# A four-layer graph network on one core: the count lookup moves from the second GIN pass into the first relational pass, and the start is put in another order

### Which function is being tuned?

```python
def _rgcn_conv(x, W, root, bias, src, dst, etype):
    R, N = (W.shape[0], x.shape[0])
    xW = jnp.einsum('ni,rio->rno', x, W)
    msgs = xW[etype, src]
    seg = etype * N + dst
    agg = jax.ops.segment_sum(msgs, seg, num_segments=R * N)
    cnt = jax.ops.segment_sum(jnp.ones_like(seg, dtype=x.dtype), seg, num_segments=R * N)
    agg = agg / jnp.maximum(cnt, 1.0)[:, None]
    agg = agg.reshape(R, N, -1).sum(axis=0)
    return agg + x @ root + bias
```

### What was edited?

The lookup of the counts goes from GIN2 to RGCN1, where it is done for the chunk whose weights are being made. It now ends in the reciprocal of the count. The node step pieces of GIN2 are placed a little differently around the link products. In RGCN1 a fetch of edge types, a one-hot split, eight small products and a read-back come ahead of the weights of every eight columns. The accumulator half that holds the counts is cleared at the start of RGCN2 and no longer at the start of RGCN1.

At the start, the lists of edges are loaded behind the node features and by the sync queue, the folded vectors are evaluated ahead of the window checks, the node products begin ahead of the product that spreads the bases, the accumulator is cleared by GpSimd and not by VectorE, the list of types is written later, and the first two index lists are fetched before the wait for the stored lists.

```diff
@@ sync: loads @@
-            sp.dma_start(stage[0][0:QP, :].bitcast(I32), et64_q).then_inc(head_loaded, 16)
             for k in range(4):
                 cols = slice(XT[k] * P, XT[k + 1] * P)
                 sp.dma_start(X[:, cols], xT[:, cols]).then_inc(x_loaded[k], 16)
+            for dst, src in ((stage[0][0:QP, :].bitcast(I32), et64_q), (dst_i, dst_pt), (src_i[:], src_pt), (et64_i[:], et64_pt)):
+                sp.dma_start(dst, src).then_inc(edges_loaded, 16)
@@ sync: turn of RGCN1 @@
                         sp.dma_start(idx[k][:], rows[:, bass.ds(T * (2 * G) + k * G, G)]).then_inc(idx_ready[k], 16)
+                        if p == RGCN1:
+                            for g in (2 * k, 2 * k + 1):
+                                load_types(T, g, t)
@@ sync: first turn of GAT @@
                             sp.wait_ge(emptied, off)
-                            sp.sem_inc(waited, 1)
+                            for half in range(2):
+                                sp.wait_ge(s["chunk_done", half], t)
+                                sp.sem_inc(waited, 1)
+                                sp.dma_start(idx[half][:], rows[:, bass.ds(T * (2 * G) + half * G, G)]).then_inc(idx_ready[half], 16)
                             sp.wait_ge(lists_out, 16 * 3)
@@ GpSimd @@
+            pool.memset(acc[:].rearrange("p a n -> p (a n)"), 0.0).then_inc(acc_zeroed, 1)
             pool.wait_ge(x_copied, 16)
-            pool.wait_ge(head_loaded, 16 * 6)
+            pool.wait_ge(head_loaded, 16 * 5)
@@ TensorE @@
-            pe.wait_ge(v0, V0["diagw"])
-            pe.matmul(bank[2][:, 0:3 * QP], ones[0:QP, :], spread_q, start=True, stop=True).then_inc(t0, 1)
             for k in range(4):
+                if k == 1:
+                    pe.wait_ge(v0, V0["diagw"])
+                    pe.matmul(bank[2][:, 0:3 * QP], ones[0:QP, :], spread_q, start=True, stop=True).then_inc(t0, 1)
...
+                        if p == RGCN1:
+                            pick(T, 2 * k, t)
+                            pick(T, 2 * k + 1, t)
                         pe.wait_ge(s["weights_ready", k], t + 1)
...
                         at("end", 1)
-                        pick(T, 0, u)
                         linked(T, (1,))
@@ VectorE @@
             tick0(vec.tensor_reduce(bq[:], dq, AX.X, ALU.min), "qmin")
+            dve.wait_ge(t0, T0["vv"])
+            tick0(vec.tensor_copy(vv[:], bank[0][:, 0:3]), "vv")
...
-            vec.memset(acc[:].rearrange("p a n -> p (a n)"), 0.0).then_inc(acc_zeroed, 1)
...
                 if p == RGCN1:
-                    pre(vec.tensor_scalar(w_edge[:], w_edge[:], 1.0, None, ALU.max))
-                    pre(vec.reciprocal(w_edge[:], w_edge[:]))
+                    pre(vec.memset(w_edge[:], 0.0))
+                if p == RGCN2:
                     pre(vec.memset(acc[:, 1, :], 0.0))
...
                     vec.tensor_tensor(tmp, own, bank[PICK_BANK][:, 0:GH * W].rearrange("p (g w) -> p g w", g=GH),
                                       ALU.mult).then_inc(pick_taken, 1)
+                    dve.wait_ge(pick_taken, taken)
+                    step(vec.tensor_reduce(found, tmp, AX.X, ALU.add))
+                    step(vec.tensor_scalar(share, found, 1.0, None, ALU.max))
+                    step(vec.reciprocal(share, share))
+                    step(vec.scalar_tensor_tensor(share, found, 1.0, share, ALU.min, ALU.mult))
                     cols = bass.ds(T * (2 * G) + g * GH, GH)
+                    step(vec.tensor_tensor(ex[:, g // 2, g % 2 * GH:(g % 2 + 1) * GH], w_edge[:, cols], share, ALU.add))
+                    step(vec.tensor_tensor(w_edge[:, cols], w_edge[:, cols], share, ALU.add))
...
+                        if p == RGCN1:
+                            split_types(2 * k, t)
+                            for j in range(2):
+                                step(vec.tensor_tensor(gat_hot[j], iota_8, over_8(rel[:, half_cols(T, k, j)]), ALU.is_equal))
+                            settle()
+                            dve.sem_inc(waited, 1)
+                            for j in range(2):
+                                take_pick(T, 2 * k + j, t, gat_hot[j])
+                                if j == 0:
+                                    split_types(2 * k + 1, t)
+                                ins = vec.tensor_tensor(wo[k][:, 0, j * 8:(j + 1) * 8, :], gat_hot[j],
+                                                        over_8(ex[:, k, j * 8:(j + 1) * 8]), ALU.mult)
+                            ins.then_inc(s["weights_ready", k], 1)
```

More of the change, by code:

```diff
@@ L300, in build @@
         edge_terms = [bank[4][:, k * G * 3:(k + 1) * G * 3].rearrange("p (g n) -> p g n", n=3) for k in range(2)]
+        PICK_BANK = 6
         gat_hot = [oh[:, j * 8:(j + 1) * 8, :] for j in range(2)]
@@ L536, in build @@
         V0 = {n: k + 1 for k, n in enumerate(
-            ["iota", "pidx", "ident", "ones", "kind1", "kind2", "set1", "set2", "set3", "set4", "iota_p", "in_set_p", "zero_p", "pad", "qmin", "qcl", "qmsk", "qmax", "qspan", "qwide", "twice", "twice_in", "twice_max", "wide0", "wide1", "vv", "v3b", "u2b",
+            ["iota", "pidx", "ident", "ones", "kind1", "kind2", "set1", "set2", "set3", "set4", "iota_p", "in_set_p", "zero_p", "pad", "qmin", "vv", "v3b", "u2b", "qcl", "qmsk", "qmax", "qspan", "qwide", "twice", "twice_in", "twice_max", "wide0", "wide1",
              "diag", "diagw"] + [f"need{j}" for j in range(NT)] +
-            ["spans", "wide", "late", "later", "flag", "far", "keepf", "base_keep", "flag_i", "type_list", "place0", "place1", "c64", "type_hi", "type_left", "type_mid", "type_rest", "type_lo"]
-            + [f"type_term{k}" for k in range(2)] + ["pcol", "node_hi", "node_left", "node_mid", "node_lo", "base_i", "base_f", "rel", "neg1", "neg2", "neg3", "neg4",
+            ["spans", "wide", "late", "later", "flag", "far", "keepf", "base_keep", "flag_i", "place0", "place1", "c64", "type_hi", "type_left", "type_mid", "type_rest", "type_lo"]
+            + [f"type_term{k}" for k in range(2)] + ["pcol", "node_hi", "node_left", "node_mid", "node_lo", "type_list", "base_i", "base_f", "rel", "neg1", "neg2", "neg3", "neg4",
              "off", "R", "eps", "VL", "VLI", "ident_b", "count_row"])}
@@ L566, in _ @@
                 sp.dma_start(dst, src).then_inc(loaded, 16)
-            sp.wait_ge(edges_loaded, 48)
+            sp.wait_ge(edges_loaded, 16 * 4)
             needed, off = sweeping(sp)
+            sp.wait_ge(v0, V0["type_list"])
+            sp.dma_start(type_list.rearrange("o (q e) -> (o q) e", q=QP), type_half).then_inc(lists_out, 16)
             for p in range(6):
@@ L572, in _ @@
                 if p == RGCN1:
-                    sp.wait_ge(rows_made, 1)
+                    sp.wait_ge(rows_made, 2)
                     sp.wait_ge(S[GIN2]["hi_ready"], TAILS_IN_ALL)
@@ L616, in side_turn @@
                             sp.sem_inc(waited, 1)
-                        if first:
-                            sp.wait_ge(s["chunk_done", k], t)
-                        else:
+                        if not first:
                             before = sp.snap(T * (16 * QUAD))
@@ L622, in side_turn @@
                                 sp.wait_ge(landed[k][q], before)
-                        sp.sem_inc(waited, 1)
-                        sp.dma_start(idx[k][:], rows[:, bass.ds(T * (2 * G) + k * G, G)]).then_inc(idx_ready[k], 16)
-                        if not first:
+                            sp.sem_inc(waited, 1)
+                            sp.dma_start(idx[k][:], rows[:, bass.ds(T * (2 * G) + k * G, G)]).then_inc(idx_ready[k], 16)
                             sp.wait_ge(terms_made, sp.snap(T * 2 + (k - 1)))
@@ L642, in load_types @@
                 def load_types(T, g, u):
[L644 to L649, removed]
+                    sp.wait_ge(types_hot, sp.snap(u * 4 + g))
+                    for first in (0, 32):
+                        sp.dma_start(types[first:first + NREL, :],
+                                     et8_flat[0:1, bass.ds(T * (2 * G * P) + g * GH * P, GH * P)].to_broadcast(
+                                         [NREL, GH * P])).then_inc(types_loaded, 16)
                 before_links = NB if p == GIN2 else 0
@@ L683, in gin_turn @@
                         load_parts((3, 4, 5))
[L684 to L689, removed]
+                        load_links(T, (3, 4, 5))
                         return
-                    load_links(T, (0, 1))
-                    load_types(T, 0, u)
-                    load_links(T, (2,))
+                    load_links(T, (0, 1, 2))
                     load_idx(T, 0, 1, r)
[L695 to L703, removed]
+                    load_links(T, (3, 4, 5))
                 own = by_rows(x_rows if p == GAT else table_gin1)
@@ L803, in _ @@
         def _(act):
[L805 to L808, removed]
             act.wait_ge(v0, V0["place1"])
@@ L965, in _ @@
         def _(pe):
-            pe.wait_ge(head_loaded, 16 * 5)
```

(65 more changed lines are left out.)

21 lines of the change are left out of this document (3 added, 18 removed).

### What does the profiler show before the change?

The page is one execution under the profiler, slowest core; times in us unless marked ns, Lnnn a source line. Parts: engine busy times, 40 slices in busy tenths (PEclk is TensorE's granted clock), DMA queues, the critical chain, the costliest instruction groups (busy, mean ns, idle before and its releaser), DMA issues. The chain is left out here.

```text
span 5803.0 us, 76095 instructions
## 1 busy us (share of the span) xinstructions
PE 3464.8 (60%) x22441; PEld 2693.2 (46%) x22442; DVE 2013.1 (35%) x6000; ACT 516.2 (9%) x896; POOL 4049.0 (70%) x4168
## 2 busy tenths in 40 slices
PE   3777776678997788873545555444444444444444
PEld 2444443447887677753343343333333333333333
DVE  4665656663343555651111111211111121122221
ACT  2322233220000000010000000000000000000000
POOL 3767766766775655547777777677777767777776
PEclk9778877778998899985555555555555555555555
DMA  6434434435665566642222222222222212222221
GB/s 118 120 107 117 115 106 112 114 100 152 165 168 141 165 170 174 178 141 53 82 67 82 81 81 82 62 55 56 56 56 56 54 49 54 55 56 56 56 56 51
DMA packets 465622, 554.02 MB, mean 95 GB/s; under 512 B 149743, under 2 KB 374514, under 8 KB 465474
## 3 DMA queue, kind: packets, MB, share of 16 engines
q0 software_dynamic: 133920, 276.53, 19.0%
q1 hardware_dynamic: 246600, 153.22, 10.3%
q10 hardware_dynamic: 84954, 122.72, 6.4%
HBM read 428.57 MB, written 124.63 MB: 95 GB/s over the span
## 5 line engine op out<-in xcount | busy, mean ns | idle before, releaser
L767 POOL DMA_INDIRECT msgs<-table_rel,idx x1664 | 1588.2, 954 | 574.1 <-issue 573.8
L1052 PE MATMUL bank<-wo,msgs 128*128 128x40 f32 x4992 | 963.8, 368 | 1040.4 <-DMA msgs<-table_rel,idx 812.2
L1052 PEld LDWEIGHTS bank<-wo,msgs 128*128 128x128 f32 x4992 | 919.8, 280 | 1123.3 <-DMA msgs<-table_rel,idx 722.5
L767 POOL DMA_INDIRECT msgs<-table,idx x832 | 863.7, 1038 | 416.0 <-issue 340.5
L767 POOL DMA_INDIRECT msgs<-table_gin,idx x832 | 797.0, 958 | 473.6 <-issue 282.7
L767 POOL DMA_INDIRECT msgs<-table_basis,idx x832 | 795.5, 956 | 272.3 <-issue 271.3
L1050 PE MATMUL bank<-wo,msgs 128*128 128x80 f32 x1664 | 403.8, 429 | 554.7 <-DMA msgs<-table_basis,idx 385.8
L1050 PEld LDWEIGHTS bank<-wo,msgs 128*128 128x128 f32 x1664 | 367.8, 328 | 591.2 <-DMA msgs<-table_basis,idx 354.9
L1551 DVE TENSOR_TENSOR acc<-acc,bank 128x40 f32 x624 | 122.8, 197 | 1490.9 <-PE bank L1052 1446.8
L1006 PE MATMUL bank<-late,link_third 128*128 128x490 bf16 x1664 | 500.9, 463 | 69.3 <-DVE late L1526 45.6
L1088 PE MATMUL bank<-msgs,xs 128*128 128x160 bf16 x5148 | 456.2, 256 | 67.5 <-DMA msgs<-links 36.0
(11 more groups left out here) (243 smaller groups left out, 3219.7 us busy)
## 6 DMA issues: line engine op xcount, KB each, us to landing
links<-wo ACTq DMA_DIRECT2D x208, 245.0 KB
msgs<-links SPq DMA_DIRECT2D x156, 320.0 KB
link_third<-links SPq DMA_DIRECT2D x104, 320.0 KB
msgs<-table_rel,idx POOLq DMA_INDIRECT x1664
table_rel<-stage ACTq DMA_DIRECT2D x50, 512.0 KB, 2.9
table_rel<-late ACTq DMA_DIRECT2D x48, 512.0 KB, 3.3
msgs<-links SPq DMA_DIRECT2D x52, 360.0 KB
work<-type_list SPq DMA_DIRECT2D x52, 256.0 KB
```

The costliest lines, as they stand in the source:

```text
L767: pool.indirect_dma_start(out=msgs[k][:, c, 0:width], out_offset=None, in_=tables[p], in_offset=bass.IndirectOffsetOnAxis(ap=idx[k][:, c:c ...
L1052: m = pe.matmul(o[:, 0:W], msgs[k][:, c, 0:D], wo[k][:, 0, c, :], **st)
```

### How fast was the old version?

| | |
|---|---|
| median time | 5784.35 us |
| the profiled execution: its time, its span | 5804.79 us, 5803.0 us |
| busy: TensorE, VectorE, ScalarE, GpSimd | 3464.8, 2013.1, 516.2, 4049.0 us |
| first and last gather of GAT start at | 80.7, 1284.6 us |
| first and last gather of the two GIN passes start at | 1325.0, 2555.1 us |
| first gather of GIN2 starts at about | 1899.8 us |
| first gather of RGCN1, last gather of RGCN2 start at | 2601.1, 4717.4 us |
| first and last gather of BASIS start at | 4737.7, 5785.2 us |
| idle of GpSimd before the gathers of RGCN1 and RGCN2 | 574.1 us, of which 573.8 "issue" and 0.3 TensorE |

### What happened to the run time?

Change in run time: -1.6%.

The changed kernel takes 5689.03 us, the median of 4 runs (5687.33 to 5696.11), against 5785.03 us for the kernel before (4 runs, 5769.78 to 5788.23). The ratio is 0.9841, with a 95% interval from 0.9828 to 0.9854: faster by 1.59%, or 92 us. The profiled execution has a span of 5685.5 us; that of before had 5803.0 us.

The account below looks back on a forecast made before the run. The prediction took GIN2 to be bound by TensorE and RGCN1 by GpSimd. It summed 5784 − 50 (GIN2) − 15 (start) = 5719 us, with 0 for RGCN1, and expected 5720 us, 5690 to 5752.

Parts of the forecast that it names:

- GIN2 is bound by TensorE: In GIN2, TensorE was taken as the bound: 567.32 us busy of 665 at a clock of 0.93.
- 73 us of TensorE's time: In GIN2, the lookup's products and the idle ahead of them, for all 104 groups: 64.1 × 104/91 = 73 us.
- the cut to 50 us: In GIN2, 50 of the 73 us return; link transfers, wide products' evictions and a turn's 16 gathers then end waits last.
- more than 150 us: In GIN2, VectorE's splits and read-backs for the lookup, which it loses, sum to more than 150 us.
- The first relational pass takes the lookup for 0 us: In RGCN1, bound by GpSimd, the new chain fits behind the other buffer's gathers: 0 us.
- The room of the other buffer's gathers: In RGCN1, a chunk of 16 gathers lasts 20 us; beside the node step the buffers leave some 20 us of room.
- the chain of a chunk, estimated at 10 us: In RGCN1, twice a split of 1.2 us, eight products, a 0.5 us reduce and short steps: 10 us a chunk.
- The start, 15 us: At the start, GAT ends only about 15 us earlier, since the first chunk's scores need the stored list.
- a first gather near 60 us: At the start, earlier products and a gather not behind the second store move it from 80.71 to near 60 us.
- the second and the third term: In the predicted sum, GIN2 giving 50 us and RGCN1 costing 0 us.

### Why the prediction came near in the time, and which of its steps failed

The forecast was 5720 us, with a range of 5690 to 5752, and faster by 65 us. The kernel takes 5689.03 us by its median and 5692 us by the ratio, at the lower edge of the range, and is faster by 92 us. The direction was right and the size too small by some 30 us; of the steps behind it, most have to be corrected.

**The main cause: the second GIN pass without the lookup of the counts** (a fetch of edge types, a one-hot split on VectorE, eight products on TensorE and a read-back on VectorE, four times a turn). It is 95 us shorter between its first and last gather (671.6 to 576.6 us), and 9 us shorter from there to the next pass; some 4 us of it is the pace of the gathers, which differs between the two profiled executions. The rest of the change nearly cancels: 22 us given at the start, 25 to 31 us taken in the first relational pass. Why the lookup cost so much was shown by taking parts of it out of the kernel before. Without TensorE's products and their waits the kernel was 0.23% faster (13 us); without the type fetches in the sync queue 0.29% (17 us); without both, with VectorE's splits and read-backs all in place, 1.66% (96 us). The turn was held twice over: by TensorE, which works in program order and stood at each lookup until VectorE had made the split, and by the sync queue, in which a type fetch waited for the split before it and kept link and index fetches behind it. When one of the two was opened, the other kept the turn at nearly its length. The change opens both.

**"GIN2 is bound by TensorE", 73 us of TensorE's time, of which 50 come back.** TensorE was one of two bounds, and the prediction saw only this one. It was busy 85% of the pass, and with its waits for splits and links there was next to no time left, which looked like proof. But with 85 us of products and waits taken from it, it stood longer ahead of link products (96 us, from 59) and for gathered rows (23.5 us, from none), worked at a clock of 0.89 instead of 0.93, and the kernel gained 13 us. An engine that is always busy or waiting need not be the only bound. Not counted was the type fetch in the sync queue, 340.4 us of waiting there for the split. Without these fetches TensorE is the bound that it was taken for: taking its part out as well was then worth 79 us. So the 73 us were about right for a pass whose other gate is open, as in the change; the cut to 50 us for link transfers and gathers that would then end the waits was the term of the sum that was mis-sized, and the pass with its end gave some 100 us. The Trainium skill, "Perfetto Trace Analysis", section "Identifying the Most-Contended Engine", takes the engine of the highest occupancy for the most contended one, to be optimized first, and judges TensorE by its arithmetic throughput (MFU) and the busy share of its weight loads. In this pass of the kernel before weight loads are busy 71% (479.3 of 671.6 us), matmuls 85%, GpSimd 59% and VectorE 58%; that points to TensorE, and the run without its part, 0.23%, shows that a busy share alone did not tell what would be gained.

**VectorE's work.** Its more than 150 us were named beside TensorE's as lost with the lookup, without a term of their own. As work it was worth little: with all of it kept and nobody waiting for it, the second GIN pass took 587.5 us, against 576.6 with the work gone. As a gate it was worth much: with the type fetches kept and TensorE's part gone, cutting the splits and read-backs out of the gate moved the gain from 13 us to 70.

**"The first relational pass takes the lookup for 0 us".** The room of the other buffer's gathers was read rightly for a plain chunk: the chain of a chunk, estimated at 10 us, took 9.2 us where it was looked at, and in 15 of the 26 turns GpSimd never waits beyond its pace. The pass cost 25 us all the same, from its first gather to the first of the next, and some 31 us if both executions had one pace. GpSimd stands 29.0 us beyond its pace. 20.0 us of it come at the second chunk of ten turns with a node step, where the index list stood in the sync queue behind a type fetch that waited for VectorE, which was at the node step; 9.0 us come in the last turn, 7.6 of it in the same way. With the type fetches put behind both index fetches the 29.0 us fell to 7.8. Only 5 us of that reached the next pass, and the time showed no gain clear of the noise (0.9829 against 0.9841), since the last turn then ends in the chain of split, product and read-back: from the last gather's start to the end of the last products it took 22.3 us, in the changed kernel 6.5 us and in the kernel before 5.6. The prediction looked at engines and buffers in the steady turn and beside the node step, and neither at the queue nor at the end of the pass.

**The start, 15 us.** Forecast was a first gather near 60 us and a gain of 15 us, since the scores of the first chunk need the stored list. The first gather came at 58.9 us, where it was 80.7. No loss of the 21.8 us shows behind it: the attention pass took 1242.6 us from there to the next pass, and 1244.3 before, and in the executions of eight kernels with the old start it took 1241 to 1257 us, so a loss of a few us would not be seen. VectorE does wait 21.3 us for the stored list (22.1 before), but no gather of the first four turns starts more than 0.6 us late; the two buffers covered the wait. With the index lists fetched behind the stored lists again the kernel took 5699.89 us against 5689.03, and its first gather came 13.7 us later.

In sum, by the traces and with the pace taken out: start -22, second GIN pass and its end -100, first relational pass +31. The predicted sum was -15, -50 and 0. The errors of the second and the third term had opposite signs and partly cancelled; that the total came within some 30 us is luck in this part.

### What carries over to other kernels?

When a turn is run by several in-order queues, take a candidate's work and waits away and see whether the waits come back elsewhere before calling it the bound, and take two candidates away together as well as one by one. Two queues that wait for the same producer hide each other: here each alone gave 13 or 17 us, both 96. Look in the DMA-issuing queue for fetches that wait for a late engine, since everything behind them, needed or not, waits too. When work is moved under the shadow of another stage's gathers, price the last turn on its own: 9.0 of the 29.0 us of new waits stood there.

### What did the runs show of the hardware?

The clearing that was moved from VectorE to GpSimd takes 10.60 us there, as long as it took on VectorE (10.53 us), but it is not free for VectorE. The conversion of a 128x128 tile, which started 0.12 us after it, lasted 10.56 us until the clearing ended; in the kernel before, the same instruction took 0.23 us (the last line).

```profile
5.66 10.60 POOL L732 MEMSET acc<- 128x12560 f32 x1
...
5.78 10.56 DVE L1284 CAST iota<-work 128x128 f32<-128x128 int32 x1 [5.66 <-POOL late L731]
...
5.78 0.23 DVE L1299 CAST iota<-work 128x128 f32<-128x128 int32 x1 [5.66 <-POOL late L742]
```

The Trainium skill, "SBUF — State Buffer", section "Who interferes with whom", says that VectorE in a two-port mode and GpSimd share a pair of ports, that whoever comes first keeps it for the whole instruction, and that the other is fully blocked; the trace agrees, with 10.56 us for 0.23, though no row shows in which mode the conversion ran. Whether the start gains from a clearing placed elsewhere was not tried.

The other surprise is the small product: eight bf16 products of 40 columns each, over 40 rows, took some 385 ns together in the kernel before, and one product of 320 columns in their place 322 ns, only 16% less.
